# A chunked selective scan: chunks of 127 rows that run across the four directions, and its dt·x product held in SBUF

### Which function is being tuned?

```python
dlt = softplus(einsum('bkrl,kdr->bkdl', dlt, dt_proj_w) + dt_proj_b)
dA  = dlt[..., None] * A_log
phi = exp(-cumsum(dA, axis=3))
dbx = dlt[..., None] * swapaxes(b, 2, 3)[:, :, None] * xs[..., None]
h   = phi * cumsum(dbx / (phi + 1e-12), axis=3)
y   = einsum('bkdln,bknl->bkdl', h, c) + Ds * xs       # then the four directions are added
```

### What was edited?

The four directions are laid end to end on one axis of positions, with a gap of 14 positions behind each, and this axis is cut into 73 chunks of 127 rows and 19 groups. A chunk that holds the end of one direction and the start of the next uses a triangle of its own (`border`), loaded by DMA, and its exponent is made in two or three bands of rows; the work of a group that holds such a border is done in two runs. ScalarE copies the turned product dt·x from PSUM to `xt` in SBUF, and `drive` reads `xt`. GpSimd's additions of the states use two buffers of `half` instead of four, one after the other, still seven a step. The token norms issue TensorE's two products alternately, let ScalarE's functions follow each other from one table, and the weights of the spectral and feed-forward layers are made in the middle of the norm.

```diff
-ROWS = 122
-NCH = -(-L // ROWS)
+ROWS = 127
+BEGIN = [k * ((L // ROWS) * ROWS + 32) for k in range(K)]
+NCH = -(-(BEGIN[-1] + L) // ROWS)
...
-KSTEPS = B * NCH
-STEPS = K * KSTEPS
+NG = -(-NCH // GCH)
+STEPS = B * NCH
...
+        xt = sb("n_xt", [ROWS, B, E])
...
                     for h in range(2):
                         pos = 2 * q + h
                         gd = (pos + (8 if a % B else 0)) % GD
-                        mm = nc.tensor.matmul(ps_z[0:ROWS + 1, i % 2, h * N * DE:(h + 1) * N * DE],
-                                              zt[:, a % ZR, pos, :], ad[:, a // KSTEPS % 2, gd, :],
-                                              start=True, stop=True)
+                        for k, r0, r1 in bands(chunk_of(a)):
+                            mm = nc.tensor.matmul(ps_z[r0:r1, i % 2, h * N * DE:(h + 1) * N * DE],
+                                                  zt[:, a % ZR, pos, r0:r1], ad[:, k % 2, gd, :],
+                                                  start=True, stop=True)
...
                 n = ROWS if chunk_of(j) == 0 else ROWS + 1
-                nc.tensor.matmul(ps_s[0:ROWS + 1, i % 3, 0:2 * E], s.tri[0:n, :],
+                tri = s.tri
+                if chunk_of(j) in borders:
+                    pe.wait_ge(border_in, 16 * (borders.index(chunk_of(j)) + 1))
+                    tri = s.border
+                nc.tensor.matmul(ps_s[0:ROWS + 1, i % 3, 0:2 * E], tri[0:n, :],
                                  xs[0:n, j % B, p * 2 * E:(p + 1) * 2 * E], start=True, stop=True).then_inc(tri_mm, 1)
...
+            def copy_x(j):
+                act.wait_ge(x_mm, j + 1)
+                if j >= 2:
+                    act.wait_ge(x_done, 8 * (j - 1))
+                nc.scalar.activation(xt[:, j % 2, :], ps_x[0:ROWS, j % 2, 0:E], ACT.Copy).then_inc(x_copied, 1)
...
                     gain(j, 1)
+                    copy_x(j)
                     gain(j, 2)
...
             def drive(j, p):
                 if p == 0:
-                    dve.wait_ge(x_mm, j + 1)
+                    dve.wait_ge(x_copied, j + 1)
...
-                                                  by_gd(ps_x[0:ROWS, j % 2, 0:E]), ALU.mult, ALU.mult)
+                                                  by_gd(xt[:, j % 2, :]), ALU.mult, ALU.mult)
...
                     halve(s_, 0)
                     halve(s_, 1)
+                    add_half(s_, 1)
                     halve(s_, 2)
-                    add_halves(s_, 0)
+                    add_half(s_, 2)
                     halve(s_, 3)
-                    add_halves(s_, 2)
                     add_quads(s_)
...
-        for i in range(2 * n_p):
-            p = i % n_p
+        for i, (kind, p) in enumerate(order):
...
-    def scalar(act):
-        for p in range(n_p):
+    def scalar(act, extra=None):
+        act.preload_act_table_set("natural_log_exp_and_others")
```

More of the change, by code:

```diff
@@ L86, in rows, with runs, gaps @@
     return ap.rearrange("p (h w) -> p h w", w=W)
-ROWS = 122
-NCH = -(-L // ROWS)
+ROWS = 127
+BEGIN = [k * ((L // ROWS) * ROWS + 32) for k in range(K)]
+NCH = -(-(BEGIN[-1] + L) // ROWS)
 GCH = 4
-GPK = -(-NCH // GCH)
 GW = GCH * ROWS
-NG = K * GPK
-KSTEPS = B * NCH
-STEPS = K * KSTEPS
+NG = -(-NCH // GCH)
+STEPS = B * NCH
+def runs(lo, hi):
+    spans = [(k, max(lo, BEGIN[k]), min(hi, BEGIN[k] + L)) for k in range(K)]
+    return [(k, a - BEGIN[k], e - a, a - lo) for k, a, e in spans if a < e]
+def gaps(lo, hi):
+    edges = [0] + [c for _, _, n, at in runs(lo, hi) for c in (at, at + n)] + [hi - lo]
+    return [(a, e - a) for a, e in zip(edges[::2], edges[1::2]) if a < e]
 GD, DE = E // N, N
@@ L104 @@
 PR, ZR, LEAD = 4, 3, 2
+AHEAD = 4
 def front(nc, d, s):
@@ L153, in _ @@
             sp.dma_start(s.tri[:, :], d["tri"]).then_inc(scan_in, 16)
+            sp.dma_start(s.border[:, :], d["border"][0]).then_inc(s.border_in, 16)
             for t, n in ((0, 1), (1, 5), (2, 2 + NPIECE)):
@@ L335, in scan, with bands @@
         z_in = [sem(f"n_z_in{i}") for i in range(ZR)]
+        border_in, x_copied = s.border_in, sem("n_x_copied")
         block = ctx.enter_context(nc.Block())
-        first = [g // GPK * KSTEPS + g % GPK * B * GCH for g in range(NG)]
-        width = [min(GW, L - g % GPK * GW) for g in range(NG)]
-        held = [min(GCH, NCH - g % GPK * GCH) * ROWS for g in range(NG)]
-        group_at = {j: g for j, g in zip(first, range(NG))}
-        group_of = lambda j: j // KSTEPS * GPK + j % KSTEPS // (B * GCH)
-        chunk_of = lambda j: j % KSTEPS // B
+        first = [B * GCH * g for g in range(NG)]
+        held = [min(GCH, NCH - GCH * g) * ROWS for g in range(NG)]
+        runs_of = [runs(g * GW, g * GW + held[g]) for g in range(NG)]
+        gaps_of = [gaps(g * GW, g * GW + held[g]) for g in range(NG)]
+        xg_loads = [16 * sum(len(r) for r in runs_of[1:g + 1]) for g in range(NG)]
+        last_chunk = [(BEGIN[k] + L - 1) // ROWS for k in range(K)]
+        group_at = {j: g for j, g in zip(first, range(NG))}
+        group_of = lambda j: j // (B * GCH)
+        chunk_of = lambda j: j // B
+        borders = last_chunk[:-1]
+        def bands(c):
+            pieces = [(k, at) for k, _, _, at in runs(c * ROWS, (c + 1) * ROWS)]
+            if len(pieces) == 1:
+                return [(pieces[0][0], 0, ROWS + 1)]
+            (k, _), (k1, r) = pieces
+            return [(k, 0, r)] + ([(k1, r, 2 * r), (k1, 2 * r, ROWS + 1)] if r == 32 else [(k1, r, ROWS + 1)])
         real = lambda j: 0 <= j < STEPS
@@ L383, in bank_free, with xi_of @@
                 pe.wait_ge(bc_copied, a + 1)
[L385 to L389, removed]
+        def xi_of(g, r):
+            k, lo, n, at = runs_of[g][r]
+            return s.xi[:, :, lo:lo + n] if g == 0 else xg[:, :, at:at + n]
         @block.sync
@@ L393, in load_xi @@
             def load_xi(g):
-                k, lo = g // GPK, g % GPK * GW
-                lo = L - lo - width[g] if k % 2 else lo
                 if g == 1:
                     sp.wait_ge(s.xi_stored, 16 * TILES)
-                if k == 2 and g % GPK == 0:
-                    sp.wait_ge(s.turned_stored, 16 * TILES)
                 if g > 1:
                     sp.wait_ge(dtx_done, g)
-                sp.dma_start(xg[:, :, 0:width[g]], s.xi_dram[k // 2, :, :, lo:lo + width[g]]).then_inc(xg_in, 16)
+                for k, lo, n, at in runs_of[g]:
+                    if k == 2:
+                        sp.wait_ge(s.turned_stored, 16 * TILES)
+                    lo = L - lo - n if k % 2 else lo
+                    sp.dma_start(xg[:, :, at:at + n], s.xi_dram[k // 2, :, :, lo:lo + n]).then_inc(xg_in, 16)
             def store_parts(g):
@@ L427, in _ @@
                     load_xi(g)
[L428 to L431, removed]
+                for i, c in enumerate(borders[:-1]):
+                    if s_ == B * c + 10:
+                        sp.wait_ge(dt_mm, TILES * (c // GCH + 1))
+                        sp.dma_start(s.wdt[:, i % 2, :, :], d["wdt"][:, i + 2]).then_inc(wdt_in[i % 2], 16)
+                        sp.wait_ge(tri_mm, 8 * B * (c + 1))
+                        sp.dma_start(s.border[:, :], d["border"][i + 1]).then_inc(border_in, 16)
             sp.wait_ge(dbc_mm, NG)
             sp.dma_start(s.gate_center[:, :, :], d["e_center"]).then_inc(s.gate_in, 16)
-            load_rest = [g for g in range(2, NG) if first[g] - DBC_LEAD - 4 < FROM]
-            assert not load_rest
         @block.tensor
@@ L456, in fill @@
                     if a:
[L457 to L461, removed]
+                        pe.wait_ge(xg_in, xg_loads[a])
+                    for r, (k, _, n, at_) in enumerate(runs_of[a]):
+                        src = xi_of(a, r)
+                        for u in range(TILES):
+                            mm = nc.tensor.matmul(ps_z[0:DBC, i % 2, at_:at_ + n], s.xp[:, k, u, :], src[:, u, :],
+                                                  start=(u == 0), stop=(u == TILES - 1))
                     mm.then_inc(dbc_mm, 1)
@@ L464, in fill @@
                     pe.wait_ge(dbc_copied, a + 1)
[L465 to L468, removed]
+                    for k, _, n, at_ in runs_of[a]:
+                        if k >= 2:
+                            pe.wait_ge(wdt_in[k % 2], 16)
+                        mm = nc.tensor.matmul(ps_z[:, i % 2, at_:at_ + n], s.wdt[:, k % 2, q, :], dbc[0:B * R, at_:at_ + n],
+                                              start=True, stop=True)
+                    mm.then_inc(dt_mm, 1)
                 else:
@@ L505, in sum_states @@
                 unit = s.ident[0:ROWS, 0:ROWS]
[L506 to L510, removed]
+                for t, p0, b, lo, hi in ((0, 0, 0, 0, EM), (1, 0, 1, HALF, E), (2, 0, 0, EM, E), (2, HALF, 1, 0, HALF)):
+                    for m in range(2):
+                        mm = nc.tensor.matmul(ps_y[p0:p0 + hi - lo, t * ROWS:(t + 1) * ROWS], quad[:, b, m, lo:hi], unit,
+                                              start=(m == 0), stop=(m == 1))
```

(166 more changed lines are left out.)

60 lines of the change are left out of this document (26 added, 34 removed).

### What does the profiler show before the change?

One profiled execution on the slowest core, in us unless ns is written; L12 is line 12 of the kernel. 1 busy time (PEld: TensorE's weight loads), 2 busy tenths in 40 slices (PEclk: granted clock), 3 DMA queues, 4 the chain that ended last, 5 costly groups with the idle time before them and its releaser, 6 DMA issues. The chain is left out here.

```text
span 2481.5 us, 31625 instructions
## 1 busy us (share of the span) xinstructions
PE 2128.1 (86%) x8970; PEld 1307.4 (53%) x8970; DVE 2051.9 (83%) x5348; ACT 1793.3 (72%) x2412; POOL 1477.1 (60%) x1371
## 2 busy tenths in 40 slices
PE   6588888888898889889888888888887995599995
PEld 3245455455455545545545555555554552499972
DVE  7389999999999999999999999999994597633336
ACT  2298888888888888888888888888992543333346
POOL 3567887788688778879877877877876000000001
PEclk9789999999999999999999999999999997799996
DMA  2331121222122112212211221221211100003010
GB/s 67 130 68 42 36 55 40 45 46 55 36 45 52 41 36 55 56 30 51 51 35 37 59 53 24 59 50 26 41 24 53 29 1 19 19 1 79 1 50 29
DMA packets 229024, 107.02 MB, mean 43 GB/s; under 512 B 193379, under 2 KB 224923, under 8 KB 227416
## 3 DMA queue, kind: packets, MB, share of 16 engines
q1 hardware_dynamic: 228576, 104.36, 18.2%
q0 software_dynamic: 112, 0.53, 0.1%
q10 hardware_dynamic: 168, 0.12, 0.0%
HBM read 74.74 MB, written 30.21 MB: 42 GB/s over the span
## 5 line engine op out<-in xcount | busy, mean ns | idle before, releaser
L481 PE MATMUL n_ps_s<-s_u,s_tri 123*123 123x384 f32 (+1 forms) x2432 | 1071.5, 529 | 154.2 <-DVE s_u L773 151.7
L773 DVE SCALAR_TENSOR_TENSOR s_u<-s_phi,n_bc,n_ps_s 123x192 f32<-123x192 f32 x2432 | 882.6, 402 | 82.6 <-PE n_ps_s L481 82.6
L763 DVE SCALAR_TENSOR_TENSOR s_u<-s_u,n_bc,n_ps_x 122x192 f32<-122x192 f32 x2432 | 883.5, 402 | 9.0 <-ACT s_u L569 5.1
L671 POOL TENSOR_TENSOR n_half<-s_u 122x384 f32<-122x384 f32 x608 | 613.4, 1020 | 301.5 <-DVE s_u L773 295.9
L552 ACT ACTIVATE s_phi<-n_ps_z 123x512 f32<-123x512 f32 x912 | 530.2, 595 | 140.6 <-PE n_ps_z L451 136.1
L481 PEld LDWEIGHTS n_ps_s<-s_u,s_tri 123*123 123x123 f32 (+1 forms) x2432 | 378.1, 193 | 393.3 <-issue 201.4
L564 ACT ACTIVATE s_u<-s_phi,s_eps 122x1024 f32<-122x1024 f32 x456 | 522.3, 1145 | 0.0
L569 ACT ACTIVATE s_u<-s_u 122x1024 f32<-122x1024 f32 x456 | 465.5, 1057 | 0.0
L451 PEld LDWEIGHTS n_ps_z<-n_ad,n_z 96*123 96x123 bf16 x1824 | 245.2, 145 | 340.0 <-issue 169.5
L451 PE MATMUL n_ps_z<-n_ad,n_z 96*123 96x256 bf16 x1824 | 364.6, 292 | 32.3 <-ACT s_phi L552 10.4
L675 POOL TENSOR_TENSOR n_half<-n_half 122x384 f32<-122x384 f32 x304 | 319.5, 1051 | 11.9
(11 more groups left out here) (205 smaller groups left out, 2325.1 us busy)
## 6 DMA issues: line engine op xcount, KB each, us to landing
n_z<-zc_scratch SPq DMA_DIRECT2D x912, 45.8 KB, 2.6
zc_scratch<-n_parts SPq DMA_DIRECT2D x48, 366.0 KB, 3.1
n_xg<-xi_scratch SPq DMA_DIRECT2D x15, 732.0 KB, 4.5
s_tw<-in_tw SPq DMA_DIRECT2D x8, 648.0 KB, 4.7
xi_scratch<-s_phi SPq DMA_DIRECT2D x3, 1152.0 KB, 4.2
xi_scratch<-s_u SPq DMA_DIRECT2D x3, 1152.0 KB, 8.2
p_ti<-in_ti SPq DMA_DIRECT2D x8, 432.0 KB, 3.8
zc_scratch<-n_parts SPq DMA_DIRECT2D x12, 274.5 KB, 2.7
```

Of the source, the lines that this page charges most:

```text
L481: nc.tensor.matmul(ps_s[0:ROWS + 1, i % 3, 0:2 * E], s.tri[0:n, :], xs[0:n, j % B, p * 2 * E:(p + 1) * 2 * E], start=True, stop=True).then ...
L671: p_.tensor_tensor(half[:, i, :], x[:, 0:2 * E], x[:, 2 * E:4 * E], ALU.add).then_inc(halved, 1)
L763: ins = v_.scalar_tensor_tensor(by_gd(xs[0:ROWS, j % B, n * E:(n + 1) * E]), by_state(gs[0:ROWS, j % 2, :], n), scalar(j, ROWS, 0, n), by_ ...
L773: ins = v_.scalar_tensor_tensor(by_gd(xs[0:ROWS + 1, j % B, n * E:(n + 1) * E]), by_state(phi[0:ROWS + 1, j % PR, :], n), scalar(j, ROWS + ...
```

### How long did it take before?

| | before |
|---|---|
| median of 3 runs | 2484.43 us (2484.15 to 2488.64) |
| the profiled execution | 2484.16 us, span 2481.5 us |
| busy share of the span | TensorE 86%, VectorE 83%, ScalarE 72%, GpSimd 60% |
| 800 to 1200 us, all scan | TensorE 356.4, VectorE 376.1, ScalarE 346.5, GpSimd 312.6 us busy; granted clock 0.94 |
| ScalarE's three wide functions in the scan | L552 530.2, L564 522.3, L569 465.5 us |
| ScalarE's table loads in the two norms | L1214 and L1219, four each, 1283 ns a load |

### Did it help?

Slower: a run takes 21.2% more time than it did.

The changed kernel took 3013.14 us (median of 4 runs, 3007.34 to 3020.03) against 2485.2 us before (4 runs): 1.2122 times as long, 95% interval 1.2087 to 1.2158. The profiled execution took 3007.34 us, its span is 3005.5 us. The loss is all in the scan.

The account below looks back on a forecast made before the run. VectorE was taken to bound the scan, 11.43 us a step; 2484 + 219 for 146 steps near 13.4 us - 18 for the norms = 2685, lowered to 2650 us if engines fall into step; range 2395 to 2750.

Parts of the forecast that it names:

- the gain of 1.0 us a step for operands in SBUF: Selective scan: VectorE products with an SBUF operand pass in 0.26 us instead of 0.325, an assumption, winning 1.0 us a step.
- The waits: Selective scan: VectorE's first products and GpSimd's operations, both reading SBUF, wait for each other, 3.5 us a step in all.
- The new reading makes the two engines wait for each other, as in a stage ahead of the scan: Scan: meetings cost as in the front, where eight VectorE products took 24.8 us instead of 21.2 beside GpSimd's copy.
- About 0.35 us for each of seven additions, over 1 us for a group's long operations, 3.5 us a step.: Scan: what VectorE's first products and GpSimd's operations lose by meeting, in every step.
- A step is near 13.4 us.: Scan: step time after the change with some border work; 146 steps need 1,956 us, 219 more than before.
- engines that would fall into step: Scan: the sum of 2685 us comes out somewhat less if engines fall into step, giving 2650.
- Six steps fewer save 69 us.: Scan: 73 chunks for two images make 146 steps in place of 152, removing 6 x 11.43 = 69 us.
- The two token norms save about 18 us.: Token norms: table loads go and ScalarE's functions overlap TensorE, saving about 18 us.
- The strongest way to the other side, that the two engines interleave without waiting: Scan: no waits, VectorE's gain limited only by ScalarE at about 11.2 us a step; about 2380 us; chance of faster 0.25.

### Why the prediction had the right side and the wrong size

The kernel took 3013.1 us in place of 2485.2; 2650 had been predicted. The main cause of these 528 us: VectorE's products with dt·x (`drive`) read two SBUF tensors after the change, GpSimd's operations read SBUF too, and a `drive` product that begins while one of GpSimd's additions of 1.0 us or one of its longer operations runs is done only about 0.2 us behind its end. With that one operand read from PSUM again, and all the rest of the change kept, the kernel took 2434.1 us: the operand cost 579 us, and the rest of the change gained a little over 50. With the operand kept in SBUF and GpSimd's seven additions of a step cut from 384 to 32 columns it took 2570.1 us, so most of it lies beside these additions. The Trainium skill, page "SBUF — State Buffer", section "Who interferes with whom", says that a VectorE instruction with two SBUF inputs contends with a GpSimd instruction that reads SBUF, and that the ports the two engines share are an exclusive lock. The trace agrees: products that met a GpSimd addition of 1.04 us ended about 0.2 us behind it, and VectorE's other products (`weigh`), with one operand in PSUM, kept their 0.73 us a pair beside a GpSimd operation of 3.07 us. Whether it is GpSimd's reads or its writes that hold the product, no run here separates.

The step that failed most is the gain of 1.0 us a step for operands in SBUF, 146 us over the scan: there was none. The waits, the cause of the slowdown, were foreseen and put 68 us too low.

Point by point:

- *The new reading makes the two engines wait for each other, as in a stage ahead of the scan (the front).* Right: there eight VectorE products with two SBUF tensors took 24.8 us in place of 21.2 beside a GpSimd copy. One of them, 6.25 us long in place of 2.62, carried all of it, as it stood until the copy was done. In the scan it is nearly always VectorE that waits.
- *About 0.35 us for each of seven additions, over 1 us for a group's long operations, 3.5 us a step.* The mechanism was right, the size a little low. Measured: (3013.1 - 2434.1) / 146 = 3.97 us a step. The part that goes with short additions is 443 / 146 = 3.0 us, 0.43 us for each of seven, and the part that stays is 136 / 146 = 0.9 us. The 0.35 had no working behind it. The 0.43 is a mean: by the trace's records the four additions of a step that read VectorE's products cost `drive` about 0.7 us each, and the three that add up their sums, which run mostly beside a `weigh` pair, about 0.1.
- *Products that read SBUF pass in 0.26 us in place of 0.325, which gives back 1.0 us a step.* This is the term that failed. It was called an assumption, no row stood behind it, and the runs show no gain: a pair of products passes in 0.65 us, 0.325 each, from either memory where nothing is in its way. The Trainium skill, page "VectorE: DVE Perf Modes", section "The TRN2 errata — SBUF-src ops pay a fixed extra latency per instruction", has 58 fixed cycles for VectorE from SBUF and 120 from PSUM, by which one would estimate 0.26 and 0.325 us for 192 elements; it also says that the figure of 58 came out too low for a copy. The second time is what the trace shows, the first is not, and the measurement decides.
- *A step is near 13.4 us.* The terms written down add up to 11.43 - 1.0 + 3.5 = 13.9 us; the step was put 0.5 us lower than its own sum, which is 77 us over 146 steps, and the last 35 us were taken off for engines that would fall into step, with nothing to show it. The runs show no such saving.
- *Six steps fewer save 69 us.* Too much: with the operand back in PSUM, and so without the waits, the scan took 1701.0 us against 1740.6, 40 us less, since a step then takes 11.65 us in place of 11.45. Borders, longer groups and ScalarE's copy are in that step together; which of them makes the 0.2 us was not separated.
- *The two token norms save about 18 us.* Nearly: all that lies behind the scan took 581.5 us in place of 594.5, 13 less.

Together: 15.6 us a step in place of 13.4 is 0.47 from the waits, 1.0 from the gain that was none, 0.2 from the longer step and 0.5 from the sum that did not add up. *The strongest way to the other side, that the two engines interleave without waiting*, is not what additions of 1.0 us do; the additions of 32 columns, 0.25 to 0.3 us each, did run beside these products without holding them up.

### What carries over to other kernels?

Before an operand of a VectorE product of two tensors is moved from PSUM to SBUF, look at what GpSimd does in the same stretch: here one such operand cost 579 us, more than ten times the 55 us that the rest of the change gained. The trace before had the sign of it already, in a stage where the two engines meet by chance: look for an operation that takes longer there than its twin a few lines on, as the product of 6.25 us beside those of 2.62. And a gain that one hopes for from a faster operand needs a row that shows it, otherwise the sum is made without it.

### What did the runs show of the hardware that was not expected?

The waiting falls nearly all on one engine. In the 146 steps of the scan GpSimd was busy 1378.4 us, against 1346.5 with the operand back in PSUM, 32 us more; VectorE was busy 2241.5 against 1600.5, 641 us more. A reason that fits, though no run tests it: VectorE's products last about 0.4 us, so GpSimd gets in soon, while GpSimd's additions last 1.0 us and its longest operation 5.5.

Short GpSimd operations held nothing up. Beside additions of 32 columns, mostly 0.25 to 0.30 us each, 1072 `drive` products lasted 0.406 us on average, as long as those that met nothing. Why these pass and additions of 1.0 us do not, the runs do not show.

A waiting VectorE shows as busy. The page gave VectorE 88% of the span after the change and 83% before; only the mean of one group beside its twin of nearly the same shape (676 against 401 ns) told that part of it was standing.

TensorE's mean granted clock over the scan fell from 0.95 to 0.86 of the full 2.4 GHz while it waited for VectorE (526.8 us before its triangle sums, 151.7 in the kernel before), and those sums took 601 ns in place of 529. With the operand back in PSUM the clock was 0.96 and a sum took 533 ns. In the changed kernel this costs little: in the scan VectorE's `weigh` waited 32.6 us for these sums, less than the 82.6 of the kernel before.
